# A four-layer graph network on one core: layer 2's first norm finished inside the feed loop, and the result stored through two queues

## The chip, the cores and the metric

One core of a Trainium2 chip runs the whole program. The metric is the device time of one execution in microseconds; times of single instructions come from one profiled execution. Engines: PE is TensorE, DVE VectorE, ACT ScalarE, POOL GpSimd, SP SyncE. A trailing q (SPq, ACTq) marks the engine's sequencer, where transfers are issued.

## What is computed

Four layers of a graph network on 3125 nodes with 256 features and 53125 edges. Each layer adds to x what it makes of the normed x. The change touches the head of the third (layer index 2) and the last store:

```python
h = jnp.maximum(_layernorm(x, axis=-1), 0.0)          # (x - mean) / sqrt(var + 1e-5), then relu
x = x + _L2_gnn_ref(h, ...)

# in _L2_gnn_ref(node_features = h, ...)
enh = node_features + 0.1 * query_emb[None, :]
Q = (enh @ Wq + bq).reshape(N, H, D)
K = (enh @ Wk + bk).reshape(N, H, D)
V = (enh @ Wv + bv).reshape(N, H, D)
... # attention over the edges
x = out + node_features                               # out + bo + h, normed again
```

The result is the x behind the last layer, 3125 x 256 in float32.

## The kernel before

The nodes stand on 125 partitions in NB = 25 tiles of 256 columns: `x` (the tensor `x_nodes`) and `h` (`l2_out`) are [125, 25, 256] and stay in SBUF. The program is a chain of phases; between two phases all engines meet at a barrier. Each phase gives every engine an instruction list of its own, written out by hand, and the engines meet through semaphores. An engine runs its list in order, so what stands behind a wait is held up by it.

**The head of layer 2** is `layer_2_scores`. SP loads three weights, six bias rows (each broadcast to 125 partitions) and a small table: eight of these transfers count on `w_loaded`, the two of bo and beta on `ends_loaded`. POOL goes on with a scatter of edge records (L255), a rest of work from before. DVE first runs `center` (L136 to L148): the statistics of all 25 tiles (L140, L143), the variance plus epsilon (L145), a copy of the means (L146), and the subtraction of the means from all of x into h in one instruction of 6400 columns (L148). ACT takes the root of the variances (L1185), DVE the reciprocal (L1247), and one more instruction of 6400 columns makes h = max(h, 0) * 1/std (L1248). Each of these is a `step`: the next instruction waits, by a semaphore, until the one before has ended. L1250 to L1252 prepare two small operands and clear the scores.

Then comes `feed_products` (L226 to L242) on DVE, with `turn_and_multiply` (L194 to L222) on PE. It runs over five groups of TG = 5 tiles. For each group DVE fills five slots (L1262: h + 0.1 * query), then copies five transposed tiles out of PSUM (L237), then takes 15 products, q, k and v for each tile, out of PSUM with their biases (L1261). With each v it also adds beta-side biases to x (L1259) and h (L1260). PE transposes each slot (L212, two transposes a tile) and then multiplies (L221, six passes a tile: 30 a group, 60 records in the trace). The counters of the semaphores `filled`, `turned`, `turned_taken`, `multiplied` and `product_taken` tie the two lists together. After each group SP stores its k and v to the DRAM table `tab_kv` (L1146, L1147).

Behind the loop DVE waits until all v are stored (`v_stored`) and then works on v (L1269), on the edge records and their indices; the last of those frees POOL's gathers (L1179), with which the long edge loop begins.

**The end** is `layer_3_pool`. After the edge loop DVE divides the sums (L2111) and adds them to x (L2113), group by group, and signals each of the five groups on `x_ready`. SP waits for each and stores it (L2006, 640 kB each, 125 partitions with a run of 5120 bytes); it waits for all five stores, and the program ends.

Of the kernel before, what the change touches and what calls it, by code (L numbers as in the profile page):

```python
# [5 lines left out]
ALU = mybir.AluOpType  # L6
# [12 lines left out]
NB = 25  # L19
# [40 lines left out]
TG = 5  # L60
# [33 lines left out]
class Phase:  # L94
# [9 lines left out]
    def sb(self, name, shape, dt=F32):  # L104
        return self.ctx.enter_context(self.nc.sbuf_tensor(f"{self.name}_{name}", shape, dt))
# [4 lines left out]
    def sem(self, name):  # L110
        self.sems.append(self.nc.alloc_semaphore(f"{self.name}_{name}"))
        return self.sems[-1]
# [9 lines left out]
def at(i, k, c):  # L122

    return i * k + c


def bcast_rows(vec, rows):
    return vec.rearrange("(a d) -> a d", a=1).to_broadcast([rows, vec.shape[0]])


def wide(a):

    return a.unsqueeze(2).to_broadcast([NR, NB, D])


def center(step, x, out, moments, stats, var_ready):  # L136

    dve = step.eng
    for b in range(NB):
        last = dve.bn_stats(moments[:, b, 0:6], x[:, b, :])  # L140
    step(last)
    for b in range(NB):
        last = dve.bn_aggr(moments[:, b, 6:8], moments[:, b, 0:6])  # L143
    step(last)
    dve.tensor_scalar(stats[:, 1, :], moments[:, :, 7], 1e-5, None, ALU.add).then_inc(var_ready, 1)  # L145
    step(dve.tensor_copy(stats[:, 0, :], moments[:, :, 6]))  # L146
    if out is not None:
        step(dve.tensor_tensor(out, x, wide(stats[:, 0, :]), ALU.subtract))  # L148


def tile_slot(ps, j):

    return ps[:, j % ps.shape[1], 0:256]
# [8 lines left out]
def each_round(eng, rounds, body):  # L162

    body(0)
    with eng.Fori(1, rounds) as i:
        body(i)


def wait_for(eng, sem, value):

    if not isinstance(value, int) or value > 0:
        eng.wait_ge(sem, value)  # L172
# [21 lines left out]
def turned_tile(ps, j):  # L194
    return tile_slot(ps, j)[:, 0:2 * NR].rearrange("p (k n) -> p k n", k=2)
# [30 lines left out]
def feed_products(dve, fill, take, slots, ps_turned, turned_slots, ps_product, sems, nw=1):  # L226


    filled, turned, turned_taken, multiplied, product_taken = sems
    with dve.Fori(0, NB // TG) as g:  # L230
        for j in range(TG):
            dve.wait_ge(turned, at(g, TG, j + 1))
            fill(g * TG + j, slots[:, j, :]).then_inc(filled, 1)
        for j in range(TG):
            dve.wait_ge(turned, at(g, TG, TG + j + 1))
            dve.wait_ge(multiplied, at(g, TG * nw, (j + 1) * nw))
            dve.tensor_copy(turned_slots[:, j, :, :], turned_tile(ps_turned, j)).then_inc(turned_taken, 1)  # L237
        for p in range(TG * nw):
            dve.wait_ge(multiplied, at(g, TG * nw, TG * nw + p + 1))
            take(g * TG + p // nw, p % nw, tile_slot(ps_product, p)[0:NR, :]).then_inc(product_taken, 1)  # L240
    dve.wait_ge(product_taken, (NB + TG) * nw)
# [831 lines left out]
def layer_2(nc, t, c, rec_dst):  # L1073

    with Phase(nc, "l2") as phase:
        sb = phase.sb
        b = {}
        b["h"] = c["l2_out"]
        b["v"] = sb("v", [NR, NB, D + H])
        b["score"] = sb("score", [128, NT, H])  # L1080
        b["v_at"] = c["dst_pieces"][:].bitcast(I32).rearrange("p k e -> p (k e)")[:, 0:NT]
        b["tab_kv"] = nc.dram_tensor("tab_kv", (N, 2 * D), F32).ap()
        b["v_edges"] = nc.dram_tensor("v_edges", (128, NT, D), F32).ap()
        layer_2_scores(nc, t, c, b, rec_dst)
        layer_2_weights(nc, c, b)
        layer_2_values(nc, t, c, b)


def layer_2_scores(nc, t, c, b, rec_dst):

    x, iota, ident = c["x"], c["iota"], c["ident"]
    record, bucket = c["record"][:, 1], c["bucket"][:, 1]
    with Phase(nc, "l2a") as phase:
        sb, sem = phase.sb, phase.sem

        h, v, score = b["h"], b["v"], b["score"]
# [5 lines left out]
        stats = sb("stats", [NR, 3, NB])  # L1102
        moments = score[:].rearrange("p t h -> p (t h)")[0:NR, 0:NB * 8].rearrange("p (b k) -> p b k", b=NB)
        w = sb("w", [128, 3, 2, D])
        bias = sb("bias", [NR, 6, D])
# [13 lines left out]
        ps_turned, ps_product = ps[:, 0:4], ps[:, 4:7]  # L1119

        w_loaded, dstep, var_ready, std_ready = (sem(n) for n in ("w_loaded", "dstep", "var_ready", "std_ready"))
        nodes_ready, k_stored, others_ready = sem("nodes_ready"), sem("k_stored"), sem("others_ready")
        dense = [sem(n) for n in ("filled", "turned", "turned_taken", "multiplied", "product_taken")]
        sel_ready, sel_turned_ps, sel_turned_ready = (sem(n) for n in ("sel_ready", "sel_turned_ps", "sel_turned_ready"))
        rows_ps, keys_ready, products_ready, scored = (sem(n) for n in ("rows_ps", "keys_ready", "products_ready", "scored"))
# [116 lines left out]
        @block.vector  # L1242
        def _(dve):
            step = Steps(dve, dstep)
            center(step, x[:], h[:], moments, stats, var_ready)
            dve.wait_ge(std_ready, 1)
            step(dve.reciprocal(stats[:, 2, :], stats[:, 2, :]))  # L1247
            step(dve.scalar_tensor_tensor(h[:], h[:], 0.0, wide(stats[:, 2, :]), ALU.max, ALU.mult))  # L1248
            dve.wait_ge(w_loaded, 128)
            dve.tensor_scalar(rel_wide[:], rel[:].unsqueeze(1).to_broadcast([REL, H, HD]), 0.2, None, ALU.mult)  # L1250
            step(dve.tensor_scalar(bias[:, 3, :], bias[:, 3, :], 0.1, None, ALU.mult))
# [2 lines left out]
            nodes = (q, k_nodes, v)  # L1254
            dve.wait_ge(ends_loaded, 32)

            def take_product(n, m, product):
                if m == 2:
                    dve.tensor_tensor(x[:, n, :], x[:, n, :], bias[:, 5, :], ALU.add)  # L1259
                    dve.tensor_tensor(h[:, n, :], h[:, n, :], bias[:, 4, :], ALU.add)  # L1260
                return dve.tensor_tensor(nodes[m][:, n, 0:D], product, bias[:, m, :], ALU.add)  # L1261
            feed_products(dve, lambda n, slot: dve.tensor_tensor(slot, h[:, n, :], bias[:, 3, :], ALU.add),  # L1262
                          take_product,
                          slots, ps_turned, turned_slots, ps_product, dense, nw=3)
            dve.sem_inc(nodes_ready, 1)
# [692 lines left out]
def layer_3_pool(nc, t, c, b, out):  # L1958

    x, iota = c["x"], c["iota"]  # L1960
    record, bucket = c["record"][:, 0], c["bucket"][:, 0]
    with Phase(nc, "l3c") as phase:
        sb, sem = phase.sb, phase.sem
# [3 lines left out]
        bias = sb("bias", [128, H])  # L1967
# [8 lines left out]
            sem(n) for n in ("bias_loaded", "dstep", "top_ready", "tops_ready", "shifted_ready", "exp_ready"))  # L1976
        sel_ready, weights_ready, weighted_ready, weighted_1, summed, added = (
            sem(n) for n in ("sel_ready", "weights_ready", "weighted_ready", "weighted_1", "summed", "added"))
        x_ready, out_stored = sem("x_ready"), sem("out_stored")
        got = [sem(f"got{k}") for k in range(RING)]  # L1980
        back = {k: sem(f"back{k}") for k, j in BOTH if j}
        block = phase.ctx.enter_context(nc.Block())
# [1 line left out]
        def unit_got(eng, i, k):  # L1984
            alone = sum((k, j) not in BOTH for j in range(UT))
            if alone:
                eng.wait_ge(got[k], at(i, 16 * alone, 16 * alone))
            if alone < UT:
                eng.wait_ge(back[k], at(i, 16, 16))

        @block.sync
        def _(sp):
            sp.dma_start(bias[:], bcast_rows(t["L3_gnn_ab2"].rearrange("h o -> (h o)"), 128)).then_inc(bias_loaded, 16)

            def load(i):
                for k in (1, RING - 1):
                    mine = [(j, n) for (unit, j), n in BOTH.items() if unit == k]
                    wait_for(sp, weighted_ready, at(i, RING, k + 1 - RING))
                    wait_for(sp, weighted_1, at(i, RING, k + 1 - RING))
                    sp.dma_start(rows[:, k, mine[0][0]:UT, 0:D],  # L2000
                                 b["feats_edges"][:, bass.ds(i * NBOTH + mine[0][1], len(mine)), :]).then_inc(back[k], 16)
            each_round(sp, NIT, load)
            for g in range(NB // TG):
                sp.wait_ge(x_ready, g + 1)
                nodes = slice(g * TG, (g + 1) * TG)
                sp.dma_start(out.rearrange("(p b) d -> p b d", b=NB)[:, nodes, :], x[:, nodes, :]).then_inc(out_stored, 16)  # L2006
            sp.wait_ge(out_stored, 16 * (NB // TG))

        @block.gpsimd
        def _(pool):  # L2010
# [16 lines left out]
        @block.scalar  # L2027
        def _(act):
            act.wait_ge(shifted_ready, 1)
            act.activation(score[:], score[:], ACT.Exp).then_inc(exp_ready, 1)  # L2030
            act.wait_ge(exp_ready, 1)

            def body(i):
                for k in range(RING):
                    wait_for(act, summed, at(i, RING, k + 1 - RING))
                    act.copy(weighted[:, k, :, D:D + H], score[:, bass.ds((i * RING + k) * UT, UT), :]).then_inc(weights_ready, 1)  # L2036
                    unit_got(act, i, k)
                    for hd in range(H):
                        part = slice(hd * HD, (hd + 1) * HD)
                        last = act.activation(weighted[:, k, 1, part], rows[:, k, 1, part], ACT.Copy,  # L2040
                                              scale=score[:, bass.ds((i * RING + k) * UT + 1, 1), hd])
                    last.then_inc(weighted_1, 1)
            each_round(act, NIT, body)

        @block.tensor
        def _(pe):
# [91 lines left out]
```

## Time and profile before

| | us |
|---|---|
| time, median of 3 runs | 4041.77 (4041.28 to 4042.05) |
| the profiled execution's own time | 4046.08 |
| its span | 4044.3 |
| DVE busy | 3068.5 (76%) |
| PE busy | 2723.1 (67%) |
| POOL busy | 2457.1 (61%) |
| ACT busy | 2182.2 (54%) |

A line of the timeline gives the start from the span's begin, the length from the first start to the last end of the instructions it merges (x5 are five of them), the engine, the line of the kernel, the operation, what it writes and reads, and in brackets how long the engine was idle before it and what ended that. A line of the windows gives, for a stretch, its length, the busy time and the number of instructions of each engine, then the granted clock of PE (1.00 is 2.4 GHz, 0.50 is 1.2 GHz), the mean busy share of the 16 DMA engines and what they moved.

### The profile page before, as it was taken

How to read it: one execution, taken by the hardware profiler on the slowest of the kernel's cores; microseconds unless marked ns; L12 is line 12 of the kernel's file. 1: busy time of each engine (PE TensorE's matmuls, PEld its weight loads, DVE VectorE, ACT ScalarE, POOL GpSimd, SP SyncE). 2: the span in 40 equal slices, each digit the busy share in tenths (PEclk: the TensorE clock that was granted, in tenths of full speed). 3: DMA queues.
4: the chain of work that ended last, by engine and by line, in shares of the span. 5: the costliest groups of instructions: out<-in, count | busy, mean ns of one | idle time of the engine just before them, and what ended most of it. 6: DMA issues, size and time to landing. Idle time of an engine off the chain costs nothing. (4 is left out here: it accounts for less than half of the span.)

```text
span 4044.3 us, 79158 instructions
## 1 busy us (share of the span) xinstructions
PE 2723.1 (67%) x13203; PEld 1849.0 (46%) x13204; DVE 3068.5 (76%) x8772; ACT 2182.2 (54%) x10013; POOL 2457.1 (61%) x2379
## 2 busy tenths in 40 slices
PE   0311466658888766999995766768767777757663
PEld 0210244434444445777774444445545555544442
DVE  6886544457777776999998888754279999988886
ACT  2000344458888800666663666312169999966663
POOL 0787777557777763777773555300067777756663
PEclk9955555579999987999997999989889999989998
DMA  2111100033333413666673555311178888855554
GB/s 72 27 17 25 34 2 1 1 114 103 101 101 102 91 30 97 204 201 202 207 205 94 161 158 161 86 53 57 54 211 247 253 249 250 250 166 154 154 152 119
DMA packets 247586, 502.10 MB, mean 124 GB/s; under 512 B 64306, under 2 KB 149529, under 8 KB 246524
## 3 DMA queue, kind: packets, MB, share of 16 engines
q0 software_dynamic: 133424, 358.39, 31.4%
q1 hardware_dynamic: 113930, 139.89, 11.0%
q10 hardware_dynamic: 170, 3.20, 0.2%
q14 instruction: 49, 0.40, 0.0%
q8 instruction: 13, 0.21, 0.0%
HBM read 415.67 MB, written 85.55 MB: 124 GB/s over the span
## 5 line engine op out<-in xcount | busy, mean ns | idle before, releaser
L255 POOL DMA_INDIRECT rec_src<-front_src_sorted,front_src_place x416 | 467.9, 1125 | 209.7 <-issue 129.8
L1914 PE MATMUL l3b_ps<-l_hid_src,l3b_sel_turned 126*128 x1760 | 445.3, 396 | 147.2 <-DVE l3b_hid L1945 147.2
L1889 ACT ACTIVATE l3b_hid<-l3b_hid 128x129 f32<-128x129 f32 x1760 | 519.9, 297 | 44.7 <-DVE l3b_hid L1951 42.1
L190 POOL DMA_INDIRECT l_rows<-tab_h,edge_others x440 | 419.1, 952 | 199.7 <-issue 125.1
L1914 PEld LDWEIGHTS l3b_ps<-l_hid_src,l3b_sel_turned 126*128 126x128 f32 x1760 | 319.3, 191 | 236.0 <-issue 198.3
L1871 POOL DMA_INDIRECT l3b_rows<-tab_dst,edge_others x275 | 318.8, 1159 | 118.7 <-issue 69.2
L2055 PE MATMUL l3c_ps<-l3c_weighted,l3c_sel 128*125 128x260 f32 x880 | 259.4, 429 | 149.5 <-ACT l3c_weighted L2036 84.7
L1499 POOL DMA_INDIRECT l2c_rows<-tab_kv,dst_pieces x220 | 208.3, 947 | 209.4 <-DVE l2c_weighted L1554 63.2
L1526 PE MATMUL l2c_ps<-l2c_weighted,l2c_sel 128*125 128x260 f32 x880 | 253.1, 413 | 119.4 <-DVE l_v L285 90.8
L2024 POOL DMA_INDIRECT l3c_rows<-tab_both,l_feats_at x275 | 264.3, 961 | 113.0 <-issue 57.1
L1889 ACT ACTIVATION_READ_ACCUMULATOR l3b_hid<-l3b_hid (+1 forms) x1760 | 328.4, 187 | 0.0
L1200 ACT ACTIVATE l2a_keys<-l2a_keys 128x64 f32<-128x64 f32 x880 | 213.8, 244 | 182.2 <-DVE l2a_keys L1316 182.2
L2040 ACT ACTIVATE l3c_weighted<-l3c_rows,l_score 128x64 f32<-128x64 f32 x880 | 233.4, 336 | 134.1 <-DMA l3c_rows<-tab_both,l_feats_at 132.9
L1511 ACT ACTIVATE l2c_weighted<-l2c_rows,l_score 128x64 f32<-128x64 f32 x880 | 232.9, 336 | 123.7 <-DMA l2c_rows<-tab_kv,dst_pieces 119.0
L1179 POOL DMA_INDIRECT l2a_rows<-tab_kv,edge_others x220 | 209.2, 951 | 130.5 <-issue 62.5
L1951 DVE SCALAR_TENSOR_TENSOR l3b_hid<-l3b_hid,l3b_a 128x516 f32<-128x516 f32 x440 | 286.5, 696 | 0.0
L918 ACT ACTIVATE l_lane_pieces<-l_lane_flags,dst_pieces 128x128 f16<-128x128 f16 x660 | 215.9, 390 | 112.0 <-DVE l_lane_flags L1007 112.0
L2055 PEld LDWEIGHTS l3c_ps<-l3c_weighted,l3c_sel 128*125 128x125 f32 x880 | 159.1, 200 | 249.6 <-DVE l3c_acc L285 184.3
L964 PE MATMUL l_ps<-l_rows,l_sel 128*125 128x257 f32 x880 | 233.9, 389 | 36.4 <-DMA l_rows<-tab_h,edge_others 35.1
L1526 PEld LDWEIGHTS l2c_ps<-l2c_weighted,l2c_sel 128*125 128x125 f32 x880 | 150.6, 191 | 221.7 <-DVE l_v L285 156.3
L1234 PE MATMUL l2a_ps<-l2a_q,l2a_k 125*128 x880 | 251.6, 409 | 0.0
L1231 PE MATMUL l2a_ps<-l2a_rel_wide,l2a_k 64*128 64x256 f32 x880 | 250.9, 406 | 0.0
(378 smaller groups left out, 7735.8 us busy)
## 6 DMA issues: line engine op xcount, KB each, us to landing
v_edges<-l2a_rows SPq DMA_DIRECT2D x110, 256.0 KB
l2c_rows<-v_edges SPq DMA_DIRECT2D x110, 256.0 KB
feats_edges<-l3b_rows_both SPq DMA_DIRECT2D x55, 256.0 KB
l3c_rows<-feats_edges SPq DMA_DIRECT2D x55, 256.0 KB
tab_both<-l3a_both_out SPq DMA_DIRECT2D x5, 1889.6 KB
l_rows<-tab_h,edge_others POOLq DMA_INDIRECT x440
feats_edges<-l3b_rows_both SPq DMA_DIRECT2D x55, 128.0 KB
l3c_rows<-feats_edges SPq DMA_DIRECT2D x55, 128.0 KB
```

The lines of the kernel that those rows point to most:

```text
L190: pool.indirect_dma_start(rows(k, j), None, table, bass.IndirectOffsetOnAxis(ap=index[:, tile:tile + 1], axis=0)).then_inc(got[k], 16)
L255: pool.indirect_dma_start(rec, bass.IndirectOffsetOnAxis(ap=place[:, k:k + 1], axis=0), records[:, k, :], None).then_inc(group_done[n % 2] ...
L964: last = pe.matmul(ps_sum[:, k % 2 * UT + j, 0:D + 1], sel[:, k, j, 0:NR], rows[:, k, j, :], start=True, stop=True)
L1231: pe.matmul(ps[:, 4 + k % 2, j * D:(j + 1) * D], sel_turned[0:REL, k, j, 128:256], rel_wide[:].rearrange("r h d -> r (h d)"), start=True, ...
L1234: last = pe.matmul(ps[:, 2 + k % 2, j * D:(j + 1) * D], sel_turned[0:NR, k, j, 0:128], q[:, bass.ds(buckets[k * UT + j], 1), :].rearrange( ...
L1526: last = pe.matmul(ps[0:NR, k * UT + j, 0:D + H], sel[:, k, j, 0:NR], weighted[:, k, j, :], start=True, stop=True)
L1871: pool.indirect_dma_start(row_of(k, j), None, b["tab_both"] if (k, j) in BOTH else b["tab_dst"], bass.IndirectOffsetOnAxis(ap=c["other"][: ...
L1889: last = act.activation(units, units, ACT.Copy, accum_out=score[:, bass.ds((i * RING + k) * UT + j, 1), hd])
L1914: last = pe.matmul(ps[:, 2 + 2 * j + half, 0:HA // 2], sel_turned[0:NR + 1, k, j, :], hid_src[:, bass.ds(buckets[k * UT + j], 1), half * ( ...
L1951: dve.scalar_tensor_tensor(hid[:, k, j, :], hid[:, k, j, :], 0.0, a2[:], ALU.max, ALU.mult).then_inc(weighted, 1)
L2024: pool.indirect_dma_start(rows[:, k, j, :], None, b["tab_both"].rearrange("n (k w) -> (n k) w", w=FW), bass.IndirectOffsetOnAxis(ap=b["fea ...
L2055: last = pe.matmul(ps[0:NR, k * UT + j, 0:D + H], sel[:, k, j, 0:NR], weighted[:, k, j, :], start=True, stop=True)
```

## The change

Two edits that do not touch each other.

1. `center` is called without an output, so L148 is not made, and L1248 goes as well. In its place each fill makes its own tile of h: a tensor_scalar subtracts the mean and multiplies by 1/std from x into h, signals `normed`, DVE waits for that, and a scalar_tensor_tensor takes max(h, 0) plus 0.1 * query into the slot. The relu of h itself is made where bo's row is added to h, in the take of v.

2. Of the five stores of the result, SP issues the groups 0, 2 and 4, and ACT, at the end of its list, the groups 1 and 3, each with a semaphore of its own, for which the engine that issued them waits at the end.

```diff
         @block.vector
         def _(dve):
             step = Steps(dve, dstep)
-            center(step, x[:], h[:], moments, stats, var_ready)
+            center(step, x[:], None, moments, stats, var_ready)
             dve.wait_ge(std_ready, 1)
             step(dve.reciprocal(stats[:, 2, :], stats[:, 2, :]))
-            step(dve.scalar_tensor_tensor(h[:], h[:], 0.0, wide(stats[:, 2, :]), ALU.max, ALU.mult))
             dve.wait_ge(w_loaded, 128)
...
             def take_product(n, m, product):
                 if m == 2:
                     dve.tensor_tensor(x[:, n, :], x[:, n, :], bias[:, 5, :], ALU.add)
-                    dve.tensor_tensor(h[:, n, :], h[:, n, :], bias[:, 4, :], ALU.add)
+                    dve.scalar_tensor_tensor(h[:, n, :], h[:, n, :], 0.0, bias[:, 4, :], ALU.max, ALU.add)
                 return dve.tensor_tensor(nodes[m][:, n, 0:D], product, bias[:, m, :], ALU.add)
-            feed_products(dve, lambda n, slot: dve.tensor_tensor(slot, h[:, n, :], bias[:, 3, :], ALU.add),
+            def fill(n, slot):
+                dve.tensor_scalar(h[:, n, :], x[:, n, :], stats[:, 0, bass.ds(n, 1)], stats[:, 2, bass.ds(n, 1)],
+                                  ALU.subtract, ALU.mult).then_inc(normed, 1)
+                dve.wait_ge(normed, n + 1)
+                return dve.scalar_tensor_tensor(slot, h[:, n, :], 0.0, bias[:, 3, :], ALU.max, ALU.add)
+            feed_products(dve, fill,
                           take_product,
                           slots, ps_turned, turned_slots, ps_product, dense, nw=3)
...
-            for g in range(NB // TG):
+            for g in range(0, NB // TG, 2):
                 sp.wait_ge(x_ready, g + 1)
                 nodes = slice(g * TG, (g + 1) * TG)
                 sp.dma_start(out.rearrange("(p b) d -> p b d", b=NB)[:, nodes, :], x[:, nodes, :]).then_inc(out_stored, 16)
-            sp.wait_ge(out_stored, 16 * (NB // TG))
+            sp.wait_ge(out_stored, 16 * 3)
...
             each_round(act, NIT, body)
+            for g in range(1, NB // TG, 2):
+                act.wait_ge(x_ready, g + 1)
+                nodes = slice(g * TG, (g + 1) * TG)
+                act.dma_start(out.rearrange("(p b) d -> p b d", b=NB)[:, nodes, :], x[:, nodes, :]).then_inc(out_stored_1, 16)
+            act.wait_ge(out_stored_1, 16 * 2)
```

## Rows read from the trace of the kernel before

**Rows 1.** The page: its head.

```profile
span 4044.3 us, 79158 instructions
```

**Rows 2.** Timeline, 1464 to 1483 us: the root, and DVE up to the first fills.

```profile
1464.04 0.22 ACT L1185 ACTIVATE l2a_stats<-l2a_stats 125x25 f32<-125x25 f32 x1 [53.00 <-DVE l2a_stats L145]
1464.06 6.82 DVE L148 TENSOR_TENSOR l_out<-x_nodes,l2a_stats 125x6400 f32<-125x6400 f32 x1
...
1470.92 0.32 DVE L1247 RECIPROCAL l2a_stats<-l2a_stats 125x25 f32<-125x25 f32 x1
1471.27 6.83 DVE L1248 SCALAR_TENSOR_TENSOR l_out<-l_out,l2a_stats 125x6400 f32<-125x6400 f32 x1
...
1478.13 0.28 DVE L1250 TENSOR_SCALAR l2a_rel_wide<-l2a_rel 64x256 f32<-64x256 f32 x1
...
1481.04 1.77 DVE L1262 TENSOR_TENSOR l2a_rows<-l_out,l2a_bias 125x256 f32<-125x256 f32 x5 [0.44 <-DVE l_score L1252]
```

**Rows 3.** A window of 2 us, behind the loads of weights and biases.

```profile
1466.00:1468.00 2.00, 0.00 (x0) 0.00 (x0) 2.00 (x1) 0.00 (x0) 2.00 (x1) 0.50 0.00 0
```

**Rows 4.** Timeline and windows, the groups of the feed loop and their clock.

```profile
1499.35 1.75 DVE L1262 TENSOR_TENSOR l2a_rows<-l_out,l2a_bias 125x256 f32<-125x256 f32 x5
...
1516.01 1.76 DVE L1262 TENSOR_TENSOR l2a_rows<-l_out,l2a_bias 125x256 f32<-125x256 f32 x5
...
1516.56 1.36 PE L212 MATMUL l2a_ps<-ident,l2a_rows 125*128 125x125 f32 x8 [1.69 <-DVE l2a_rows L1262]
...
1518.42 13.12 PE L221 MATMUL l2a_ps<-l2a_w,l2a_keys 128*125 128x256 f32 x60
...
1532.67 1.76 DVE L1262 TENSOR_TENSOR l2a_rows<-l_out,l2a_bias 125x256 f32<-125x256 f32 x5
...
1535.29 14.30 PE L221 MATMUL l2a_ps<-l2a_w,l2a_keys 128*125 128x256 f32 x60
...
1550.73 1.76 DVE L1262 TENSOR_TENSOR l2a_rows<-l_out,l2a_bias 125x256 f32<-125x256 f32 x5
...
1534.30:1537.70 3.40, 3.35 (x10) 2.48 (x10) 2.13 (x7) 0.00 (x0) 2.48 (x4) 0.50 0.39 104
```

**Rows 5.** Timeline elsewhere: a dependent pair in a loop, and two forms of instruction.

```profile
1003.00 0.41 DVE L285 TENSOR_TENSOR l_acc<-l_acc,l_ps 125x257 f32 x1
1003.56 0.42 DVE L285 TENSOR_TENSOR l_acc<-l_acc,l_ps 125x257 f32 x1
...
2641.38 2.07 DVE L1777 SCALAR_TENSOR_TENSOR x_nodes<-l_out,l3a_scales,x_nodes 125x256 f32<-125x256 f32 x5
...
2646.39 1.71 DVE L1786 TENSOR_SCALAR l3a_slots<-x_nodes,l3a_moments,l3a_scales 125x256 f32<-125x256 f32 x5
```

**Rows 6.** Timeline: POOL's last scatter, and DVE behind the loop.

```profile
1546.57 0.95 POOL L255 DMA_INDIRECT rec_dst<-dst_sorted,dst_place  x1 [0.30 <-issue]
...
1581.06 6.65 DVE L1269 TENSOR_SCALAR l_v<-l_v,l2a_empty 125x256 f32<-125x256 f32 x25 [13.26 <-DMA tab_kv<-l_v]
```

**Rows 7.** Timeline and windows of the last 33 us.

```profile
4011.57 13.07 SPq L2006 DMA_DIRECT2D out_x<-x_nodes  x5
...
4024.00:4037.00 13.00, 0.00 (x0) 0.00 (x0) 0.36 (x1) 0.00 (x0) 0.00 (x0) 0.50 0.31 122
4040.00:4042.00 2.00, 0.00 (x0) 0.00 (x0) 0.00 (x0) 0.00 (x0) 0.00 (x0) 0.50 0.06 26
```

**Rows 8.** Windows in layer 3: a hole in PE's work and what follows.

```profile
2667.00:2670.90 3.90, 1.59 (x12) 1.17 (x10) 1.59 (x6) 1.85 (x5) 0.00 (x0) 1.00 0.00 0
2671.00:2677.70 6.70, 5.92 (x19) 4.25 (x20) 3.13 (x16) 0.00 (x0) 0.00 (x0) 0.50 0.00 0
```

**Rows 9.** Window and DMA queues (packets, MB, share), 13 to 28 us.

```profile
13.00:28.00 15.00, 0.00 (x0) 0.00 (x0) 0.00 (x0) 0.00 (x0) 0.00 (x0) 1.00 0.32 135
...
q10 hardware_dynamic: 75, 1.92, 29.8%
q1 hardware_dynamic: 75, 0.11, 2.0%
```

More of the change, by code:

```diff
@@ L1121, in layer_2_scores @@
         w_loaded, dstep, var_ready, std_ready = (sem(n) for n in ("w_loaded", "dstep", "var_ready", "std_ready"))
-        nodes_ready, k_stored, others_ready = sem("nodes_ready"), sem("k_stored"), sem("others_ready")
+        normed, nodes_ready, k_stored, others_ready = sem("normed"), sem("nodes_ready"), sem("k_stored"), sem("others_ready")
         dense = [sem(n) for n in ("filled", "turned", "turned_taken", "multiplied", "product_taken")]
@@ L1978, in layer_3_pool @@
             sem(n) for n in ("sel_ready", "weights_ready", "weighted_ready", "weighted_1", "summed", "added"))
-        x_ready, out_stored = sem("x_ready"), sem("out_stored")
+        x_ready, out_stored, out_stored_1 = sem("x_ready"), sem("out_stored"), sem("out_stored_1")
         got = [sem(f"got{k}") for k in range(RING)]
```

## The prediction

> **What bounds the kernel now.** I read the page's head first [rows 1]: the profiled execution has a span of 4044.3 us, and no engine is busy all the time, so the kernel is a row of stages with bounds of their own. The change touches two of them, and I read each in the timeline. The first is the start of layer 2. From the last statistics to the first filled slot VectorE (DVE) is busy almost without a gap, and TensorE (PE) stands idle: the subtraction at L148 and the scaling at L1248 take 6.82 and 6.83 us, and the first fill (L1262) starts at 1481.04 [rows 2]. Then come five groups of five tiles. In each, DVE fills five slots, PE transposes them, DVE copies them out, PE makes 15 products in 13.12 us, and DVE takes them [rows 4]. The order on DVE is fixed: the next group's fills stand behind the last take, when PE has run dry. So in the products PE is the bound, and in the fills DVE is (PE waits 1.69 us, then transposes as slots come). A microsecond added to the takes is hidden, one added to the fills is not. The second place is the end. SP issues the last of the five stores by 4011.57 + 13.07 = 4024.64, and the span goes on for 20 us with nothing at work but the DMA engines, whose mean share is 0.31 to 4037 [rows 7].
>
> **The change, part by part.**
>
> 1. Ahead of the loop. L148 and L1248 go. What L1248 waited for is the reciprocal (L1247), and that needs ScalarE's root, which starts at 1464.04 and takes 0.22 [rows 2]. Its end, 1464.26, plus the 0.03 us that such a step takes here (L1247 starts 0.04 after L148 ends) puts the reciprocal at 1464.29, its end 0.32 later at 1464.61, and L1250 at 1464.64 in place of 1478.13: 13.5 us earlier. The rest up to the first fill took 1481.04 - 1478.13 = 2.91 us, so that fill starts at 1467.55. Nothing else may then be late: the DMA engines' share is 0.00 from 1466 to 1468 [rows 3], so the loads of weights and biases have ended by then and the waits for them are met. A late one would cost a microsecond at most. GpSimd's scatter runs beside all this until 1547 [rows 6] and is needed only after the last group, so it isn't late if the groups end some microseconds sooner.
>
> 2. The fills. Before, five fills took 1.76 us from the first start to the last end, the last one 0.42: a start each (1.76 - 0.42) / 4 = 0.335 us [rows 4]. Now each tile has two operations, and the second waits for the first on DVE itself. The first is of the form of L1786 (five in 1.71 us, so about 0.41 each); the second is a scalar_tensor_tensor like L1777: five in 2.07, one 0.48, so a start each 0.40 us [rows 5]. For the wait in a loop there is a close neighbour: two additions at L285 of which the second waits for the first by a semaphore start 0.56 us apart, the first taking 0.41, so the wait costs 0.15 after its end [rows 5]. I take 0.41 + 0.15 + 0.41 = 0.97 us for a tile. The bounds: a step with a constant wait costs 0.03 as above, which gives 0.84; the largest such gap, 0.44 ahead of the first fill behind the memset [rows 2], gives 1.26. Behind the waiting instruction are queued the remaining fills, the copies and all takes; PE waits for them all. So each of 25 tiles costs 0.97 - 0.335 = 0.635 us more, in sum 15.9 us (bounds 12.6 and 23.1), all of it on the path, for PE has nothing else to do while slots are filled.
>
> 3. The take's addition to h becomes a scalar_tensor_tensor, 0.40 for about 0.335. Within the group the wait for PE hides it; behind the last product of a group it doesn't: 5 x 0.065 = 0.3 us.
>
> 4. PE's clock. PE was at half clock (0.50) in the fourth group from 1534.3 to 1537.7 and its 60 products there took 14.30 us for 13.12 in the third [rows 4]. The fourth group took 1550.73 - 1532.67 = 18.06 us, the third 1532.67 - 1516.01 = 16.66: such a fall costs 1.4 us. The first took 1499.35 - 1481.04 = 18.31, or 1.6 us more, since it began cold. So 3.0 us are lost in two of the five groups; around the fall PE made no products from 1518.42 + 13.12 = 1531.54 to 1535.29, 3.75 us. The change stretches that hole in every group by 5 x 0.635 = 3.2 us, to 6.9 us, with ten transposes in it. Layer 3 shows what follows such a hole: in 3.90 us PE was busy for 1.59, and then it stood at half clock for 6.7 us, busy for 5.92 of them [rows 8]. I expect that in all five groups. A half-clock stretch is 3.4 to 6.7 us long, and of it I put 4.4 us on products: half of that is lost, 2.2 us a group, 11.0 in all, against 3.0 before: 8.0 us more (bounds: 0, where it stays as it was; 13.5, where all of 6.6 us falls on products in each group).
>
> The Trainium skill has a rule that bears on this: in "TensorE: Matmul & The Clock Gate", section "Part 4: PE-mode transpose", transposes do not count as busy the way matmuls do. By it the ten transposes in the hole would not hold the clock up; the fall in the fourth group agrees, since PE had just transposed.
>
> 5. Behind the loop. DVE's pass over v starts when the store of the last group has landed, 1581.06, 13.26 us of waiting [rows 6]; everything there hangs on the end of the last group and moves with it. Nothing is gained or lost.
>
> 6. The result through two queues. Five stores of 640 kB go out at 4011.57 and after, issued as each group of sums is ready, 3.2 us apart, the last by 4024.64, yet the DMA engines hold a share of 0.31 to 4037 and fade to 0.06 in 4040 to 4042 [rows 7]. 0.31 of 16 is five engines. The issue is not the bound. Would ScalarE's queue bring other engines? The start of the kernel shows it: from 13 to 28 us the load of x (ScalarE's queue, q10) and a load on SP's queue (q1), both of 125 rows, move 75 packets each, and the share is 0.32, five engines again for both queues together [rows 9]. So the two queues share the same five, and the bytes leave no sooner. I take 0. Bounds: the steady share ends by 4038 and a small rest until 4043 is one engine's lag; if the second queue takes that lag away, up to 5.5 us are saved; an added wait at the end on ScalarE costs 0.5 at most.
>
> On this the Trainium skill, "DMA: Bandwidth & Descriptors", section "Issuing engines are not separate DMA queues", says that several issuing engines save only the time of issuing, as all transfers run on the same DMA engines. It speaks against this part of the change, and the trace agrees; by a view of two independent queues the end would be some 8 us earlier.
>
> **The sum.** - 13.5 + 15.9 + 0.3 + 8.0 + 0 = + 10.7 us. The profiled execution took 4046.08 us (span 4044.3 and 1.8 around it), 4.3 over the median of 4041.77; it would become 4056.8, and the median 4052.5.
>
> **The rivals.**
>
> A. The clock stays as it was (two falls in five groups). For it: the holes ahead of the second, third and fifth group passed without a fall. Against it: a hole of 3.9 us with 1.59 busy was enough in layer 3. The sum is then + 2.7 us: 4044.5. Chance 0.2.
>
> B. Slower still: a tile costs 1.26 us as with the 0.44 gap, 7.2 us more than forecast; or all half-clock time falls on products: about + 18: 4060. Chance 0.1.
>
> C. The second queue removes the one engine's lag at the end, the rest as forecast: + 10.7 - 5.5 = + 5.2: 4047. For it: the lag lasts 5 us with one engine at work; against it: its bytes must pass the same engine. Chance 0.1.
>
> D. The other side, faster: the wait between the two operations of a fill is hidden, as DVE takes the second up without a gap while the first drains. A tile then costs 0.335 + 0.40 = 0.735, so 10.0 us in all, the hole is shorter and the clock as before: - 13.5 + 10.0 + 0.3 = - 3.2 (4038.6), and with the lag gone - 8.7 (4033). It decides below 0.86 us a tile: 0.335 + 13.2 / 25. For it: two L1786 start 0.33 apart though each takes 0.41. Against it: L285's pair. Chance 0.08.
>
> E. Two queues carry twice as much after all, while the feed is as forecast: - 8 + 10.7 = + 2.7. Chance 0.02.
>
> The forecast has the remaining 0.5: 4048 to 4058 by its bounds. The range reaches from 4040 (between A and D) to 4060 (into B), and leaves out some 2 in 10. About 0.2% (8.1 us) is what a measurement of this kernel can tell from no change. Slower by more: most of the forecast and B, 0.52; within: A, C, E, the forecast's low end and half of D, 0.42; faster: 0.06.
>
> **What would show it.** In the changed trace: the first fill at about 1467.5 (step 1); pairs of starts 0.56 apart and a tile each 0.97 us at the new lines (step 2); the groups some 22 us long, with a granted clock of 0.50 behind each block of fills (step 4), the last group's end near 1578 in place of 1567.6; stores from two queues with a share of 0.31 and an end 19 to 20 us behind the last issue (step 6). Wrong would be: tiles under 0.86 us, a full clock through the groups, or a DMA share well over 0.31 in the last 20 us.

## The result, and the profile after

The changed kernel takes 4052.51 us (median of 9 runs, 4046.85 to 4061.64) against 4042.05 us of before in the same comparison (median of 9, 4041.16 to 4050.27). The ratio is 1.0029, with a 95% interval of 1.002 to 1.0038: 8 to 15 us slower. (The ratio is not the quotient of the two medians, which would be 1.0026, or + 10.5 us.) The profiled execution is the fastest of the nine, 4046.85 us with a span of 4045.1, only 0.8 us over the span of before. A single pair of executions therefore says little here, and what follows compares stages, from a mark at their start to a mark at their end.

The timeline of the changed kernel, from the end of the statistics to the first fills (against [rows 2]; here L1262 is the new tensor_scalar and L1265 the scalar_tensor_tensor):

```profile
1465.03 0.30 DVE L145 TENSOR_SCALAR l2a_stats<-l_score 125x25 f32<-125x25 f32 x1
...
1465.37 0.22 ACT L1185 ACTIVATE l2a_stats<-l2a_stats 125x25 f32<-125x25 f32 x1 [54.68 <-DVE l2a_stats L145]
...
1465.70 0.31 DVE L1247 RECIPROCAL l2a_stats<-l2a_stats 125x25 f32<-125x25 f32 x1 [0.34 <-ACT l2a_stats L1185]
1466.29 0.41 DVE L1249 TENSOR_SCALAR l2a_rel_wide<-l2a_rel 64x256 f32<-64x256 f32 x1 [0.28 <-DMA l2a_rel<-in_L_gnn_rel_w]
...
1469.50 0.41 DVE L1262 TENSOR_SCALAR l_out<-x_nodes,l2a_stats  x1 [0.60 <-DVE l_score L1251]
1469.94 0.43 DVE L1265 SCALAR_TENSOR_TENSOR l2a_rows<-l_out,l2a_bias 125x256 f32<-125x256 f32 x1
1470.31 0.41 DVE L1262 TENSOR_SCALAR l_out<-x_nodes,l2a_stats  x1
1470.76 0.43 DVE L1265 SCALAR_TENSOR_TENSOR l2a_rows<-l_out,l2a_bias 125x256 f32<-125x256 f32 x1
1471.10 0.41 DVE L1262 TENSOR_SCALAR l_out<-x_nodes,l2a_stats  x1
```

The start of L145 before:

```profile
1463.70 0.30 DVE L145 TENSOR_SCALAR l2a_stats<-l_score 125x25 f32<-125x25 f32 x1
```

The first fill starts 1469.50 - 1465.03 = 4.47 us behind the start of L145, where it was 1481.04 - 1463.70 = 17.34 before: both long instructions are gone and 12.9 us with them. The load for L1249 is just late, by 0.28 us, in this trace; in that of norm_only below L1249 waits for nothing. A tile's two operations start 0.44 us apart and the next tile 0.35 later: 0.79 us a tile.

The groups, on DVE and PE, and what comes behind them (against [rows 4, 6]):

```profile
1474.41 15.63 PE L221 MATMUL l2a_ps<-l2a_w,l2a_keys 128*125 128x256 f32 x60
...
1491.09 0.41 DVE L1262 TENSOR_SCALAR l_out<-x_nodes,l2a_stats  x1
...
1495.12 1.71 DVE L237 COPY l2a_keys<-l2a_ps 128x250 f32<-128x250 f32 x5
...
1496.06 15.06 PE L221 MATMUL l2a_ps<-l2a_w,l2a_keys 128*125 128x256 f32 x60
...
1532.97 0.41 DVE L1262 TENSOR_SCALAR l_out<-x_nodes,l2a_stats  x1
...
1553.55 0.40 DVE L1262 TENSOR_SCALAR l_out<-x_nodes,l2a_stats  x1
...
1587.63 6.66 DVE L1273 TENSOR_SCALAR l_v<-l_v,l2a_empty 125x256 f32<-125x256 f32 x25 [13.12 <-DMA tab_kv<-l_v]
```

Before, the first copy of the third group, and the instruction behind the last group:

```profile
1517.68 1.71 DVE L237 COPY l2a_keys<-l2a_ps 128x250 f32<-128x250 f32 x5
...
1567.62 0.18 DVE L1266 TENSOR_SCALAR l2a_empty<-in_degree 125x25 f32<-125x25 f32 x1
```

The first fill of the second group starts at 1491.09, so its five fills take 1495.12 - 1491.09 = 4.03 us to the first copy, where it was 1517.68 - 1516.01 = 1.67 before. Over all five groups the fills take 20.0 us in place of 8.4. The fourth group lasts 1553.55 - 1532.97 = 20.58 us. All five are 21.6, 21.1, 20.8, 20.6 and 20.8, together 104.8 us, for 1567.62 - 1481.04 = 86.6 before.

Windows of the changed kernel; the granted clock is the number ahead of the last two:

```profile
1470.00:1479.50 9.50, 8.27 (x22) 5.60 (x23) 5.90 (x16) 0.00 (x0) 7.30 (x8) 0.50 0.03 2
1480.00:1493.00 13.00, 10.60 (x50) 8.74 (x49) 10.02 (x28) 0.00 (x0) 9.95 (x11) 1.00 0.05 9
1493.30:1499.90 6.60, 5.70 (x16) 4.03 (x16) 3.98 (x12) 0.00 (x0) 5.00 (x6) 0.50 0.42 113
1500.10:1513.50 13.40, 11.35 (x54) 9.40 (x52) 9.82 (x28) 0.00 (x0) 9.98 (x11) 1.00 0.13 35
1513.80:1520.30 6.50, 5.62 (x16) 3.79 (x17) 4.49 (x13) 0.00 (x0) 4.98 (x6) 0.50 0.40 110
...
1534.30:1540.80 6.50, 5.71 (x17) 3.66 (x16) 4.65 (x13) 0.00 (x0) 0.00 (x0) 0.50 0.33 105
1554.80:1561.20 6.40, 5.69 (x17) 3.55 (x17) 4.72 (x13) 0.00 (x0) 0.00 (x0) 0.50 0.33 105
```

And before, in the first group:

```profile
1481.00:1486.40 5.40, 4.80 (x17) 4.18 (x18) 3.87 (x11) 0.00 (x0) 4.18 (x5) 0.50 0.03 3
```

Behind each block of fills from the second on, PE stands at half clock for about 6.5 us. Before, that happened in one block, for 3.4 us [rows 4]. In the first group PE begins at half clock in both kernels, having had no work ahead of it; that lasts until some 10 us behind the first fill in the changed kernel and until 5.4 us behind it before.

The timeline of the tail (against [rows 7]):

```profile
4014.58 13.08 SPq L2010 DMA_DIRECT2D out_x<-x_nodes  x3
...
4017.79 6.69 ACTq L2051 DMA_DIRECT2D out_x<-x_nodes  x2
...
4025.88 1.49 DVE L2122 TENSOR_TENSOR x_nodes<-x_nodes,l3c_acc 125x1280 f32<-125x1280 f32 x1
```

A window of it (the share of the DMA engines is the last number but one), and the queues from 4013 us on (packets, MB, share):

```profile
4024.00:4037.00 13.00, 0.00 (x0) 0.00 (x0) 3.33 (x7) 0.00 (x0) 0.00 (x0) 0.50 0.31 114
```

```profile
q1 hardware_dynamic: 390, 1.92, 16.0%
q10 hardware_dynamic: 260, 1.28, 10.6%
```

The last addition before, and the share in five of the last microseconds, first of before (up to 1.3 us ahead of the end), then of the changed kernel (up to 1.1 us ahead):

```profile
4022.86 1.49 DVE L2113 TENSOR_TENSOR x_nodes<-x_nodes,l3c_acc 125x1280 f32<-125x1280 f32 x1
```

```profile
4038.00:4043.00 5.00, 0.00 (x0) 0.00 (x0) 0.00 (x0) 0.00 (x0) 0.00 (x0) 0.50 0.07 28
```

```profile
4039.00:4044.00 5.00, 0.00 (x0) 0.00 (x0) 0.00 (x0) 0.00 (x0) 0.00 (x0) 0.50 0.22 88
```

Two queues carry the result, and the steady share is 0.31 as before. The end comes 4045.1 - (4025.88 + 1.49) = 17.7 us behind the last addition, before it was 4044.3 - (4022.86 + 1.49) = 19.9. The last five microseconds, in which before had about one engine at work (0.07 of 16), have three to four (0.22) in the changed kernel.

### The profile page after: what moved, and what is told of

Same layout as the page of the kernel before. It is cut to its first block and busy times, and to the rows that moved or that the text cites. A ratio compares the mean times of both kernels' runs of the same rounds, so it can differ in the third digit from the quotient of the medians.

```text
span 4045.1 us, 79182 instructions
## 1 busy us (share of the span) xinstructions
PE 2737.7 (68%) x13203; PEld 1856.7 (46%) x13204; DVE 3062.4 (76%) x8795; ACT 2181.7 (54%) x10013; POOL 2444.3 (60%) x2379
## 5 line engine op out<-in xcount | busy, mean ns | idle before, releaser
L2064 PE MATMUL l3c_ps<-l3c_weighted,l3c_sel 128*125 128x260 f32 x880 | 270.3, 445 | 145.5 <-ACT l3c_weighted L2040 71.4
L1176 POOL DMA_INDIRECT l2a_rows_alone<-tab_kv,l2a_unpacked x220 | 209.0, 950 | 67.0 <-issue 44.5
```

Of the source, the lines that this page charges most:

```text
L2064: last = pe.matmul(ps[0:NR, k * UT + j, 0:D + H], sel[:, k, j, 0:NR], weighted[:, k, j, :], start=True, stop=True)
```

## The experiments

For each kernel two stages are read from its trace. *Feed* is from the end of the statistics (the start of L145) to DVE's pass over v (L1269 of before, 1581.06 - 1463.70 = 117.4 us). *Tail* is from the last addition to the end of the span. The last column turns the ratio and its interval into microseconds.

| kernel | feed | tail | stages against before | ratio | us against before |
|---|---|---|---|---|---|
| before | 117.4 | 19.9 | | | |
| the change | 122.6 | 17.7 | + 3.0 | 1.0029 | + 12 (8 to 15) |
| both_again | 122.4 | 17.9 | + 3.0 | 1.0025 | + 10 (6 to 14) |
| both_2 | 122.8 | 18.0 | + 3.5 | 1.0026 | + 10 (6 to 14) |
| norm_only | 122.7 | 20.0 | + 5.3 | 1.0018 | + 7 (3 to 11) |
| norm_2 | 122.4 | 17.1 | + 2.2 | 1.0021 | + 8 (4 to 13) |
| queues_only | 118.0 | 18.2 | - 1.1 | 0.999 | - 4 (- 8 to 0) |
| queues_2 | 118.0 | 17.9 | - 1.4 | 1.0001 | 0 (- 4 to + 5) |
| warm_pe | 113.9 | 20.0 | - 3.5 | 0.9997 | - 1 (- 6 to + 3) |
| subtract_twice | 124.1 | 20.1 | + 6.9 | 1.0021 | + 8 (4 to 13) |
| norm_ahead | 102.7 | 20.1 | - 14.5 | 0.997 | - 12 (- 17 to - 8) |
| split_out | 115.3 | 4.6 | - 17.4 | 0.9964 | - 15 (- 20 to - 9) |
| split_queues | 117.4 | 4.7 | - 15.2 | 0.9967 | - 13 (- 19 to - 8) |
| best | 98.1 | 4.7 | - 34.5 | 0.9928 | - 29 (- 34 to - 23) |

**norm_only: the first part alone.** From the changed kernel:

```diff
-            for g in range(0, NB // TG, 2):
+            for g in range(NB // TG):
                 sp.wait_ge(x_ready, g + 1)
...
-            for g in range(1, NB // TG, 2):
-                act.wait_ge(x_ready, g + 1)
-                ...
-            act.wait_ge(out_stored_1, 16 * 2)
```

> Only the first part of the change: the norm inside the fills, the result stored by SP alone as before. Theory (the fills and PE's clock cost more than the two long instructions gave back): the pass over v behind the feed loop starts some 5 us later than before, counted from the end of the statistics, with PE at half clock behind each of the five blocks of fills; the whole is 4 to 10 us over before, ratio 1.001 to 1.0025. Rival (the loss sits in the two queues): within 2 us of before.

Measured: ratio 1.0018 (1.0008 to 1.0028), the feed at 122.7 us, 5.3 over before. At least most of the loss is in this part.

**queues_only: the second part alone.** The diff of the two store loops, on the kernel before.

> Only the second part: groups 1 and 3 of the result stored by ScalarE's queue. Theory (both queues use the same five DMA engines): the DMA share in the tail stays 0.31, the end stays 17 to 20 us behind the last addition, the whole 0 to 3 us under before. Rival (the queues disturb each other, or the wait at the end costs): 2 to 5 us over before. Second rival (the queues add up): the share goes to 0.6 and the end comes 8 us sooner.

Measured: ratio 0.999 (0.9979 to 1.0), and once more (queues_2 below) 1.0001. The tail is 18.2 us. The steady share stays where it was, so the queues don't add up, and nothing is lost either.

**warm_pe: PE kept busy while DVE fills.** On norm_only:

```diff
         for j in range(TG):
+            if spare is not None:
+                for _ in range(6 if j == 0 else 2 if j < 4 else 0):
+                    pe.matmul(spare[0:128, 0:256], weights[0][:, 0, 0:128], weights[0][:, 0, :], start=True, stop=True)
             pe.wait_ge(filled, at(g, TG, j + 1))
```

> norm_only, and PE is given matmuls that nobody reads (into a spare PSUM bank) while DVE fills the slots: six ahead of a group's first transpose, two ahead of each of the next three; the output is not touched. Theory (the stretched hole drops PE's clock, 2 us a group): the granted clock stays 1.00 from the second group on, a group takes 18.5 to 19 us in place of 20.6 to 21, and the whole is 7 to 9 us under norm_only. Rival (the clock follows from something else, or the groups are bound by DVE): groups as long as in norm_only, the whole within 2 us of it.

The added matmuls write a PSUM bank that nothing reads.

Measured: 9.1 us under norm_only by the medians (4036.98 and 4046.11), ratio to before 0.9997. The window over nearly the whole feed of this kernel:

```profile
1472.00:1568.00 96.00, 94.64 (x463) 81.84 (x462) 74.49 (x201) 0.00 (x0) 47.78 (x49) 1.00 0.19 55
```

The granted clock is 1.00 throughout. The groups are 19.0, 19.2, 19.2, 19.2 and 19.5 us, 96.1 in all for 105.0 in norm_only. So the clock costs norm_only 8.9 us, its slow first group included, with DVE's list the same; and 19.2 - 16.7 = 2.5 us a group is what the second instruction costs by itself. The groups are a little over the 18.5 to 19 expected: I had put the fills' cost at 2.4 us. Probably an added matmul holds up a transpose at times; that was not looked into.

**both_again.** The changed kernel beside its halves.

> The changed kernel as it is, beside its two halves on one chip. Theory: the sum of norm_only's and queues_only's differences, some 4 to 10 us over before. Rival (the halves act on each other): outside that sum by over 3 us.

Measured: ratio 1.0025 (1.0016 to 1.0034). By the ratios the sum of the halves is 7 - 4 = + 3 us, and both together + 10: the rival's side of the line, though the intervals of the three allow for the sum as well. By the medians it is 9.2 + 0.1 = 9.3 us for the halves and 12.0 for both, which is within the 3 us of the theory. That is taken up again below.

**norm_ahead: the same norm, one group ahead.** On norm_only, with the five groups written out on DVE:

```diff
             def take_product(n, m, product):
+                if m == 1 and n + TG < NB:
+                    norm_tile(n + TG)
                 if m == 2:
...
             def fill(n, slot):
-                dve.tensor_scalar(h[:, n, :], x[:, n, :], stats[:, 0, bass.ds(n, 1)], stats[:, 2, bass.ds(n, 1)],
-                                  ALU.subtract, ALU.mult).then_inc(normed, 1)
                 dve.wait_ge(normed, n + 1)
                 return dve.scalar_tensor_tensor(slot, h[:, n, :], 0.0, bias[:, 3, :], ALU.max, ALU.add)
+            for n in range(TG):
+                norm_tile(n)
```

> norm_only with one difference: each tile of h is made one group ahead, in the takes, where DVE waits for PE (the first five ahead of the loop), so a fill is one instruction again; the loop over the five groups is written out on DVE; the result goes through SP alone. Theory (the loss is the second instruction standing in the fills and the hole that it stretches): groups of 16.7 us again, up to two of them at 18; the pass over v starts 11 us sooner than before, counted from the end of the statistics (106 to 108 us in place of 117.4), and the whole is 9 to 12 us under before. Rival (the takes are bound by DVE, or the norm in small pieces is dear in itself): groups over 18 us, the whole not under before.

Measured: ratio 0.997 (0.9959 to 0.9981), the feed 102.7 us. The timeline in the takes, first of before, then of this kernel, and this kernel's window over the feed:

```profile
1506.37 0.42 DVE L1261 TENSOR_TENSOR l2a_k<-l2a_ps,l2a_bias 125x256 f32 x1 [0.30 <-PE l2a_ps L221]
1507.23 0.43 DVE L1259 TENSOR_TENSOR x_nodes<-x_nodes,l2a_bias 125x256 f32 x1 [0.44 <-PE l2a_ps L221]
```

```profile
1485.76 0.41 DVE L1264 TENSOR_SCALAR l_out<-x_nodes,l2a_stats 125x256 f32<-125x256 f32 x1 [0.30 <-PE l2a_ps L221]
1486.09 0.42 DVE L1273 TENSOR_TENSOR l2a_k<-l2a_ps,l2a_bias 125x256 f32<-125x256 f32 x1
1486.62 0.43 DVE L1271 TENSOR_TENSOR x_nodes<-x_nodes,l2a_bias 125x256 f32<-125x256 f32 x1
1486.96 0.42 DVE L1272 SCALAR_TENSOR_TENSOR l_out<-l_out,l2a_bias 125x256 f32<-125x256 f32 x1
1487.30 0.42 DVE L1273 TENSOR_TENSOR l_v<-l2a_ps,l2a_bias 125x256 f32<-125x256 f32 x1
1487.63 0.42 DVE L1273 TENSOR_TENSOR l2a_q<-l2a_ps,l2a_bias 125x256 f32<-125x256 f32 x1
1488.35 0.41 DVE L1264 TENSOR_SCALAR l_out<-x_nodes,l2a_stats 125x256 f32<-125x256 f32 x1 [0.30 <-PE l2a_ps L221]
```

```profile
1477.00:1556.00 79.00, 71.15 (x337) 58.92 (x335) 65.81 (x184) 0.00 (x0) 45.27 (x46) 1.00 0.23 66
```

Before, DVE waited for PE 0.30 us ahead of the take of k and 0.44 ahead of the addition to x. Now the tile's norm (L1264) stands with the take of k, and of the second wait 1486.62 - (1486.09 + 0.42) = 0.11 us is left. A tile still takes 1488.35 - 1485.76 = 2.59 us, PE's pace, and the groups 16.6 us. The instruction is the same as in the change. Its place differs, and the groups are written out in place of a loop; the writing out is worth 0.1 us a group at most, for a group took 16.66 us at full clock before and takes 16.58 here. The place turns a loss of 5 us in the feed into a gain of 14.7 in this execution. That is over the 9 to 11 expected; part of it is that this execution had no fall of the clock between its groups, and before had one.

**split_out: the stores cut by rows.** On the kernel before:

```diff
+def store_split(eng, dst, src, sem, rows=((0, 112), (112, NR))):
+    for lo, hi in rows:
+        eng.dma_start(dst[lo:hi], src[lo:hi]).then_inc(sem, 16)
...
-                sp.dma_start(out.rearrange("(p b) d -> p b d", b=NB)[:, nodes, :], x[:, nodes, :]).then_inc(out_stored, 16)
-            sp.wait_ge(out_stored, 16 * (NB // TG))
+                store_split(sp, out.rearrange("(p b) d -> p b d", b=NB)[:, nodes, :], x[:, nodes, :], out_stored)
+            sp.wait_ge(out_stored, 32 * (NB // TG))
```

> Before, with each of the five stores of the result cut by rows into one of 112 and one of 13 partitions, both on SP's queue. Theory (125 rows occupy five DMA engines, and that, not the queue, bounds the tail): the DMA share goes well over 0.31 and the end comes 6 to 8 us behind the last addition in place of 20, so the whole is 11 to 14 us under before. Rival (the tail is bound by HBM writes or by the queue): the end stays over 17 us behind.

Measured: ratio 0.9964 (0.995 to 0.9977). Its last addition, and three windows:

```profile
4029.11 1.49 DVE L2118 TENSOR_TENSOR x_nodes<-x_nodes,l3c_acc 125x1280 f32<-125x1280 f32 x1
```

```profile
4025.30:4026.70 1.40, 0.00 (x0) 0.00 (x0) 1.37 (x3) 0.00 (x0) 0.00 (x0) 0.50 1.00 307
4019.00:4024.00 5.00, 0.00 (x0) 0.00 (x0) 4.93 (x9) 0.00 (x0) 0.00 (x0) 0.50 0.72 229
4024.00:4030.00 6.00, 0.00 (x0) 0.00 (x0) 5.93 (x13) 0.00 (x0) 0.00 (x0) 0.50 0.63 200
```

With one queue, the same bytes and the same rows, the share goes from 0.31 to 0.63 and 0.72, pauses between the stores included, and to 1.00 inside a store. The end comes 4.6 us behind the last addition, sooner than the 6 to 8 I had expected, and the whole is 15 us under before, for 11 to 14 expected. The number of DMA engines at work was the bound of the tail. The Trainium skill ("DMA: Bandwidth & Descriptors", "Why a DMA increments its semaphore by 16 and not by 1") says that a transfer runs on the largest number of engines up to 16 that divides the row counts of both its sides; worked out by it, that is 5 for 125 rows, 16 for 112 and 13 for 13. The traces agree for the first two: 0.31 is 5 of 16, and 1.00 all of them. No window shows the 13 rows by themselves, and no other cut was tried, so no run here tells the row counts from cutting as such.

**split_queues: both queues, and the stores cut.** The edits of queues_only and split_out together.

> Both queues as in the change, and each store cut into 112 and 13 rows as in split_out. Theory (with more than five DMA engines at work the tail is bound by the additions, so a second queue adds nothing): the end 4.4 to 5 us behind the last addition, as in split_out (4.6), the whole 11 to 14 us under before. Rival (the second queue helps once engines are not short): under 4 us.

Measured: ratio 0.9967 (0.9954 to 0.998), tail 4.65 us, as with one queue. Beside the cut the second queue is worth nothing.

**subtract_twice: a known delay at the same place.** On the kernel before:

```diff
             center(step, x[:], h[:], moments, stats, var_ready)
+            step(dve.tensor_tensor(h[:], x[:], wide(stats[:, 0, :]), ALU.subtract))
```

> Before, with the subtraction of 6400 columns made twice: a known delay of 6.86 us at the place of the change, with nothing else moved. Theory (a microsecond in this stage is one of the whole): the pass over v starts 6.9 us later, the whole is 5.5 to 8.5 us over before. Rival (a delay here moves what follows, the edge loops or the clock at their start, against it by some microseconds more): over 10.

Measured: the feed 6.8 us longer, the whole + 8.5 us (4 to 13). So a microsecond here is about one of the whole, as in the theory; the interval does not exclude the rival's 10 and more.

**best.** norm_ahead, split_out, and the stores of k and v cut in the same way:

```diff
-                sp.dma_start(to[:, :, 0:D], k_nodes[:, nodes, :]).then_inc(k_stored, 16)
-                sp.dma_start(to[:, :, D:2 * D], v[:, nodes, 0:D]).then_inc(v_stored, 16)
+                store_split(sp, to[:, :, 0:D], k_nodes[:, nodes, :], k_stored)
+                store_split(sp, to[:, :, D:2 * D], v[:, nodes, 0:D], v_stored)
```

> norm_ahead with the result stored as in split_out and the stores of k and v after each group cut the same way. Theory: the sum of - 10 (norm ahead), - 13 (result) and - 8 to - 9 (DVE waits 13.3 us for the last store of v, which then takes a third): 28 to 33 us under before. Rival (the shorter store of v only uncovers the load of the edge records behind it on the queue): 22 to 26 under.

Measured: 4017.77 us for 4046.32 in the same comparison, ratio 0.9928 (0.9915 to 0.9942). It beats both kernels. The wait for the last store of v:

```profile
1563.13 1.14 DVE L1291 TENSOR_SCALAR l_v<-l_v,l2a_empty 125x256 f32<-125x256 f32 x4 [6.19 <-DMA tab_kv<-l_v]
```

6.19 us in place of 13.26 [rows 6]: 7 us gained, somewhat less than the 8 to 9 I had put on it. The 29 us lie in the expected 28 to 33, but the interval of 23 to 34 does not exclude the rival's 22 to 26; the shorter wait is what speaks for the theory.

**both_2, norm_2 and queues_2: for the open part.** The traces' stages account for + 3 us of the change, and both_again stood at + 10. The same three kernels again:

> The changed kernel once more, beside its halves on one chip, for the open part: it is 10 us over before by the clock of the host-side comparison, while the stages of its traces account for + 5.1 (feed) and - 2.1 (tail). Theory (the stages are all, the rest is scatter of the edge loops): + 2 to + 6 this time, and its traces' tail again near 17.8. Rival (some 5 us more are lost outside the two stages whenever both parts are in): + 8 or more, and more than norm_2 and queues_2 together by 3 or more.

> norm_only once more. Theory of the stages: + 3 to + 7 over before. Rival (the norm in the fills also costs something in a later stage): + 8 or more.

> queues_only once more. Theory (two queues take some 2 us off the tail by evening out the slow engine's lag): 0 to 4 us under before, the end 18 us behind the last addition. Rival (the gain is only in the traces): within 1 us of before or over it.

Measured: 1.0026 (1.0016 to 1.0035), 1.0021 (1.001 to 1.0033) and 1.0001 (0.9991 to 1.0012). Three things follow.

First, the tail. In the five traces with two queues and uncut stores it is 17.7 to 18.2 us, and in five of the six with one queue 19.9 to 20.1. In the last five microseconds, up to some 1.3 us ahead of the end, the DMA share is 0.22 to 0.24 in the five with two queues and 0.07 in those five with one. The sixth, norm_2, has one queue, a tail of 17.1 us and a share of 0.23. So the lag of one engine was gone with two queues each time, for some 2 us, but it can be missing with one queue too. By the ratios the queues are worth - 4 and 0 us.

Second, the halves. both_2 missed its theory of + 2 to + 6 us. It came out at its rival's first mark (8 us or more) and not at the second: it is 2 us over norm_2 and queues_2 together, not 3. So nothing speaks for the halves acting on each other.

Third, the open part. The three runs of the change each have an interval that begins above 6 us. The feed holds 5.0 to 5.4 of it, and with the shorter tail the stages hold only 3.0 to 3.5. No view places the rest. It is not seen between the two stages either: from the pass over v to the end of the last addition the fourteen traces take 2430.3 to 2453.9 us, before 2443.3, and the three of the change 2436.4 to 2439.8.

That scatter is why a single pair of executions says little: of the 0.8 us between the two profiled spans 1.3 lie ahead of L145, 5.2 in the feed, - 3.5 from there to the last addition, and - 2.2 in the tail. One cause can be seen in the head of the edge loop of layer 2. First two windows of before, then two of the changed kernel, then two of queues_only:

```profile
1597.00:1612.00 15.00, 15.00 (x40) 10.11 (x39) 5.92 (x22) 4.47 (x20) 9.46 (x10) 0.50 0.66 199
1613.00:1620.00 7.00, 7.00 (x33) 5.05 (x34) 5.88 (x20) 4.18 (x22) 4.72 (x5) 1.00 0.48 128
```

```profile
1603.00:1609.00 6.00, 6.00 (x18) 4.36 (x19) 2.10 (x13) 1.17 (x2) 4.48 (x6) 0.50 0.71 206
1610.00:1617.00 7.00, 7.00 (x35) 5.06 (x33) 5.94 (x20) 4.55 (x27) 5.48 (x6) 1.00 0.64 194
```

```profile
1599.00:1605.00 6.00, 6.00 (x19) 4.36 (x18) 2.10 (x12) 1.17 (x2) 4.48 (x6) 0.50 0.67 204
1605.50:1612.00 6.50, 6.50 (x30) 4.67 (x31) 5.50 (x17) 4.05 (x20) 4.78 (x6) 1.00 0.68 208
```

The loop starts with PE at half clock and leaves it after 16 us in the one and 6 us in the other. norm_only, the same feed as the change, has it for 16 us again, and queues_only, the feed of before, for 6. So the profiled executions differ for a reason that has no part in the change, by up to 5 us as an estimate: half of the 10 us that PE, busy all the time, stands longer at half clock.

## Why the prediction was right, and where its terms were off

The forecast was 4052.5 us, + 10.7; measured are 4052.51 and + 10.5 by the medians. The direction and the mechanism in the feed hold; the closeness of the number is luck, for the feed came out at + 5.2 us, half of the sum, and what fills it up to 10.5 is not known. One of the three signs that the prediction had named as wrong did come, a tile under 0.86 us; the full clock through the groups and a DMA share well over 0.31 did not.

1. *The long instructions:* 13.5 us were forecast to go, 12.9 did (13.1 in norm_only). The late load cost 0.28 us, within the microsecond allowed, and the stretch from L1249 to the first fill, with the memset in it, took 3.21 us where it took 2.91 before.

2. *The fills:* the step that was mis-sized. It put the wait inside a tile at 0.15 us, from the pair at L285, and the next tile 0.41 behind. The wait costs 0.03, the lower bound that stood beside it, and the scalar_tensor_tensor lets the next tile start after 0.35. A tile takes 0.79 us, not 0.97, and the fills of all groups 20.0 - 8.4 = 11.6 us more than before, for 15.9. It fell even below the lower bound of 0.84, which had the 0.40 of L1777 in it. 0.79 is under the 0.86 from which rival D expected a gain, yet no gain came, since D also needed the clock to stay as it was. Rival B's tile of 1.26 us is out.

3. *The take:* 0.3 us forecast, none measured. L1259 starts 0.34 us ahead of the next instruction, as the addition before it did.

4. *The clock:* forecast that every block of fills is followed by half clock, 8.0 us more than before. It is so in the four blocks behind the first, and the first group, at half clock from its start in both kernels, keeps it some 5 us longer. The groups' 18.2 us more, less the 11.6 of the fills, leave 6.6; warm_pe shows it from the other side, 8.9 us for all five groups, of which before had 3.0, so 5.9 more. Right in kind, and 1.4 to 2.1 us too large. Rival A (the clock as it was) is refuted by the windows. Whether the clock falls for the ten transposes in the hole or for the idle time between them, no run tells: before had the same transposes in every group and a fall in one.

5. *Behind the loop:* DVE waits 13.12 us there for 13.26, and moves with the groups, as forecast.

6. *The queues:* forecast 0, with five engines for both. The share of 0.31 with both queues at work shows the five engines, split_out that their number was the bound, and the two ratios lie on both sides of 1. The row that the forecast went by [rows 9] was a thin ground: SP's queue moved only 0.11 MB there, a share of 2.0%, so it could not show what two full queues do. Rival E is out, for its share of 0.6 never came. Rival C's condition came true in all five traces with two queues, the one engine's lag was gone, but the tail is some 2 us shorter by it and not 5.5, and in one trace with one queue the lag was missing too. One of the two intervals includes 5.5 us, the other doesn't.

By terms this gives - 12.9 + 11.6 + 6.6 + 0 = + 5.3 us, and the feed of the trace says + 5.2; the 6.6 is itself a remainder of the groups, so this sum checks only that nothing was lost between the stages' marks. The other 5 us or so of the medians, and 7 where the shorter tail counts, are open: what lies between the two stages scatters by more than that from one execution to the next, and whether something small in it follows from the change was not found.

## What to carry to other kernels

An instruction moved from ahead of a loop into it costs nothing only where its engine waits in that loop: against before, the norm by tiles lost 7 to 8 us with the tensor_scalar in the fills, where PE stood idle behind DVE, and won 12 with it in the takes, where DVE waited for PE. A hole that is stretched in PE's work cost twice here, by itself and by the half clock behind it, so count the holes before adding to one. And before adding a second queue, read the DMA share: it stood at 0.31 here with one queue and with two, and a cut of each store into 112 and 13 rows took 15 us off the tail.

## What was not expected of the hardware

A DVE instruction that waits for the one just ahead of it in a loop started 0.03 us behind its end, where the pair at L285 had shown 0.15. By the kernel's code that pair has a second wait between its instructions, for PE, and a row addressed by a register; what makes the difference was not tried. And cutting each of the five stores of the result into 112 and 13 rows shortened the tail from 19.9 to 4.6 us, where I had expected 6 to 8 us to stay.
